# Decoder layer on one core: the empty rows of the expert dispatch table, written by GpSimd in runs of 16 rows

**Profiler page.** One profiled execution on the slowest core, in us unless ns is written; L12 is line 12 of the kernel. 1 busy time (PEld: TensorE's weight loads), 2 busy tenths in 40 slices (PEclk: granted clock), 3 DMA queues, 4 the chain that ended last, 5 costly groups with the idle time before them and its releaser, 6 DMA issues. The chain is left out here.

```text
span 1275.5 us, 16412 instructions
## 1 busy us (share of the span) xinstructions
PE 847.8 (66%) x4314; PEld 678.2 (53%) x4314; DVE 812.6 (64%) x2185; ACT 496.9 (39%) x932; POOL 556.0 (44%) x663
## 2 busy tenths in 40 slices
PE   2004639367666774998998279889888721999910
PEld 2002329133333563877776068778777721999910
DVE  1004946899999365788887456866677532555556
ACT  1005745354545332444443045443444201666600
POOL 0000003565766345777776320344344371566631
PEclk9557855587787755999999579788889755999965
DMA  5998037568562116434530400000000011222232
GB/s 135 212 210 146 17 66 227 169 177 203 150 206 60 34 34 115 83 67 91 98 74 1 145 1 1 1 18 17 16 14 14 15 34 55 60 79 74 66 116 82
DMA packets 116570, 107.89 MB, mean 85 GB/s; under 512 B 18640, under 2 KB 86147, under 8 KB 116496
## 3 DMA queue, kind: packets, MB, share of 16 engines
q1 hardware_dynamic: 65312, 77.80, 23.4%
q10 hardware_dynamic: 46640, 20.69, 9.4%
q0 software_dynamic: 4544, 8.54, 2.0%
HBM read 73.67 MB, written 34.24 MB: 85 GB/s over the span
## 5 line engine op out<-in xcount | busy, mean ns | idle before, releaser
L1226 POOL TENSOR_TENSOR xa_hid_lo<-xa_hid,xa_hid_hi 128x512 fp32r<-128x512 f32 x96 | 134.4, 1416 | 53.3 <-ACT xa_hid_hi L1156 53.1
L1156 ACT ACTIVATE xa_hid_hi<-xa_hid 128x512 fp32r<-128x512 f32 x128 | 79.9, 632 | 118.6 <-DVE xa_hid L1193 118.5
L1193 DVE SCALAR_TENSOR_TENSOR xa_hid<-xa_ps_h,xa_gates 128x512 f32<-128x512 f32 x128 | 85.3, 685 | 38.2 <-PE xa_ps_h L1101 29.9
L698 POOL TENSOR_TENSOR qs<-state,qrep 128x512 f32<-128x512 f32 x64 | 80.7, 1271 | 65.5 <-PE ps_o L751 36.9
L535 POOL TENSOR_TENSOR vT<-vT,sc_rb 128x512 f32 (+1 forms) x8 | 12.9, 1610 | 192.3 <-DVE sc_rb L551 192.3
L422 DVE SCALAR_TENSOR_TENSOR conv<-pad,taps,conv 128x512 f32<-128x512 f32 x56 | 38.5, 748 | 89.8 <-ACT conv L382 89.8
L2021 POOL DMA_INDIRECT mixed_scr<-mo_y,mo_where x78 | 76.8, 985 | 42.2 <-POOL mo_where L2018 30.3
L357 PE MATMUL ps_p<-xT,wT 128*128 128x512 f32 x48 | 31.4, 806 | 95.9 <-ACT xT L373 95.9
L762 PE MATMUL ps_g<-wsel,esel 128*16 128x512 f32 x64 | 42.9, 760 | 72.3 <-POOL wsel L706 72.3
L751 PE MATMUL ps_o<-qs,ident 128*128 128x256 f32 x256 | 85.7, 494 | 0.0
L751 PEld LDWEIGHTS ps_o<-qs,ident 128*128 128x128 f32 x256 | 60.1, 246 | 45.3 <-issue 33.5
(11 more groups left out here) (278 smaller groups left out, 2486.0 us busy)
## 6 DMA issues: line engine op xcount, KB each, us to landing
slots_scr<-empty_row ACTq DMA_DIRECT2D x16, 1122.0 KB, 17.6
krep<-k_scr SPq DMA_DIRECT2D x64, 256.0 KB, 4.4
qrep<-q_scr SPq DMA_DIRECT2D x64, 256.0 KB, 6.6
xa_gates<-gate_scr SPq DMA_DIRECT2D x8, 2048.0 KB, 14.9
mo_rows<-slots_scr SPq DMA_DIRECT2D x39, 132.0 KB, 2.3
mo_mixed<-mixed_scr SPq DMA_DIRECT2D x8, 512.0 KB, 4.2
xs<-in_x_dram SPq DMA_DIRECT2D x8, 256.0 KB, 2.8
k_scr<-kT SPq DMA_DIRECT2D x8, 256.0 KB, 9.8
```

What stands on the lines that cost most here:

```text
L698: nc.gpsimd.tensor_tensor(qs[hc % 2][:, :, t % HC, :], kept[t % 2][:], qrep[c % 2][:, :, t % CH, :], ALU.mult).then_inc(qs_made, 1)
L1156: nc.scalar.activation(hid_hi[m % NS][:], hid[m % NB][:], ACT.Identity).then_inc(high, 1)
L1193: nc.vector.scalar_tensor_tensor(out=hid[m % NB][:], in0=ps_h[m % NB][:], scalar=0.0, in1=gates[j][:, m // XC, :], op0=ALU.max, op1=ALU.mu ...
L1226: nc.gpsimd.tensor_tensor(hid_lo[m % NS][:], hid[m % NB][:], hid_hi[m % NS][:].bitcast(F32), ALU.subtract).then_inc(low_pool, 1)
```

**Old kernel.**

- time, median of 3 executions: 1276.5 us (1275.42 to 1278.27)
- time of the profiled execution: 1277.25 us
- its span: 1275.5 us
- mean granted TensorE clock: 0.783 of full
- busy: PE, PEld, DVE, ACT, POOL: 847.8, 678.2, 812.6, 496.9, 556.0 us
- queue q1 (hardware_dynamic): 65312 packets, 77.80 MB, 23.4%
- queue q10 (hardware_dynamic): 46640 packets, 20.69 MB, 9.4%
- queue q0 (software_dynamic): 4544 packets, 8.54 MB, 2.0%

**Task.**

```python
# first part: 64 sequences x 64 positions x 128
k = _short_conv(x @ Wk.T + bk, wk_conv, bk_conv)      # q and v in the same way
beta = sigmoid(x @ Wbeta.T + bbeta)
v = silu(v); k = k / (knorm + EPS); v = v / (knorm + EPS); q = q / (qnorm + EPS)
o = _delta_rule(q, k, v, beta)                        # a scan over the 64 positions
...
# last part: top 2 of 8 experts for each token
probs = softmax(t @ w_gate); tw, ti = top_k(probs, 2); tw = tw / sum(tw)
for e in range(8):
    we = sum(where(ti == e, tw, 0.0))
    out = out + we[:, None] * (gelu(t @ w1[e] + b1[e]) @ w2[e] + b2[e])
```

**Modification.** The 16 transfers on ACT's queue go. GpSimd fills a tile of 128 partitions x 16 rows at the start of the projection, and issues one transfer of 2048 rows for each of the 8 groups of the projection (once x of that group is turned), one for each of the 8 groups of the scaling, and one more at its end: 17 in all. In each a partition writes one run of 16 rows (8448 bytes). GpSimd's wait for them moves from the stage that scatters the rows to the end of the delta rule.

```diff
-BLANKS = 16
+WIDE = 16
+BLANKS = XROWS // (P * WIDE)
...
-            for name, shape in (("vT", [P, S, B]),
+            for name, shape in (("empty_rows", [P, WIDE, XCOLS]), ("vT", [P, S, B]),
...
-            nc.gpsimd.memset(w["empty_row"][:], 0.0).then_inc(made, 1)
-            pool.wait_ge(made, 4)
-            nc.gpsimd.memset(w["empty_row"][:, D:D + 1], NOWHERE).then_inc(w["row_made"], 1)
+            pool.wait_ge(made, 3)
...
+def blank_rows(eng, w, scr, i):
+
+    dst = dram_ap(scr["slots_scr"], i * P * WIDE * XCOLS, [[WIDE * XCOLS, P], [1, WIDE * XCOLS]])
+    eng.dma_start(dst, w["empty_rows"][:].rearrange("p n c -> p (n c)")).then_inc(w["blank"], 16)
+
...
 # project_stage
+        @block.gpsimd
+        def _(pool):
+            nc.gpsimd.memset(w["empty_rows"][:], 0.0).then_inc(w["row_made"], 1)
+            pool.wait_ge(w["row_made"], 1)
+            nc.gpsimd.memset(w["empty_rows"][:, :, D:D + 1], NOWHERE).then_inc(w["row_made"], 1)
+            pool.wait_ge(w["row_made"], 2)
+            for g in range(G):
+                pool.wait_ge(x_turned, g + 1)
+                blank_rows(pool, w, scr, g)
...
             act.sem_inc(first_tap, 3)
-            act.wait_ge(w["row_made"], 2)
-            rows = XROWS // BLANKS
-            for i in range(BLANKS):
-                dst = dram_ap(scr["slots_scr"], i * rows * XCOLS, [[rows // P * XCOLS, P], [XCOLS, rows // P], [1, XCOLS]])
-                act.dma_start(dst, w["empty_row"][:].unsqueeze(1).to_broadcast([P, rows // P, XCOLS])).then_inc(w["blank"], 16)
             act.wait_ge(zeroed, 2)
             copy_x(0, 0)
...
 # scale_stage
             pool.sem_inc(v_scaled, CREDIT)
-            all_groups(pool, group)
+            for c in range(NCH):
+                group(c, c % 2)
+                blank_rows(pool, w, scr, G + c)
+            blank_rows(pool, w, scr, G + NCH)
...
 # delta_stage, end of GpSimd's stream
+            pool.wait_ge(w["blank"], BLANKS * 16)
...
 # where the rows are scattered
-            pool.wait_ge(w["blank"], BLANKS * 16)
             twin(0)
```

More of the change, by code:

```diff
@@ L117, in decoder_layer @@
                                 ("slots_scr", [XROWS, XCOLS]), ("mixed_scr", [2 * NTOK, D]))}
-        for name, shape in (("ones", [P, P]), ("before", [P, P]), ("rank", [P, NE]), ("region", [P, NE]),
-                            ("empty_row", [P, XCOLS])):
+        for name, shape in (("ones", [P, P]), ("before", [P, P]), ("rank", [P, NE]), ("region", [P, NE])):
             w[name] = keep(name, shape)
@@ L222, in _ @@
                 nc.gpsimd.memset(w["region"][:, e:e + 1], float(e * NTOK))
-            nc.gpsimd.memset(w["empty_row"][:], 0.0).then_inc(made, 1)
-            pool.wait_ge(made, 4)
-            nc.gpsimd.memset(w["empty_row"][:, D:D + 1], NOWHERE).then_inc(w["row_made"], 1)
+            pool.wait_ge(made, 3)
             nc.gpsimd.affine_select(out=w["before"][:], in_=w["ones"][:], compare_op=ALU.is_gt, fill=0.0, base=0,
-                                    pattern=[[1, P]], channel_multiplier=-1).then_inc(w["row_made"], 1)
+                                    pattern=[[1, P]], channel_multiplier=-1).then_inc(made, 1)
             nc.gpsimd.affine_select(out=ident[:], in_=ident[:], compare_op=ALU.not_equal, fill=1.0, base=0,
```

**Estimate beforehand.** The prediction took the kernel, where the change acts, to be bound by ACT's queue waiting for the empty-row write: 1276.5 - 78.9 (stall gone) + 6 (transfers showing in the scaling) = 1203.6 us, predicted as 1204, likely between 1194 and 1219.

**After the run.** The edit saved 4.5% of the run time.

| | before | after |
|---|---|---|
| time, median | 1275.96 us (1275.12 to 1278.27, 4 executions) | 1219.78 us (1212.73 to 1224.45, 4 executions) |
| profiled execution | 1277.25 us | 1212.73 us |
| its span | 1275.5 us | 1211.0 us |
| mean granted TensorE clock | 0.783 | 0.804 |

The changed kernel takes 0.9552 of the time before (95% interval 0.9501 to 0.9603): 56.2 us less. The prediction said 1204 us with a range of 1194 to 1219. The median lies 15.8 us above the predicted time and 0.8 us above the range; the direction and three quarters of the size were right.

What follows compares the result with a forecast made beforehand.

Steps and rivals of the forecast that it cites:

- The stall goes in full: Ahead of ACT's first copy of x: without the wait for the write it starts at about 27.2 us, saving 78.9 us.
- The projection hides its share: In the projection, DMA busy 0.11: eight transfers (8.7 MB), one of 1.08 MB in 8 us, fit and cost nothing.
- The scaling hides most of its share: In the scaling: nine transfers (9.7 MB); six after the loads begin need 19 us, of which 6 us were counted.
- the upper end of its range: 1219 us, if the whole 19 us of the six transfers in the scaling show.
- GpSimd's issues fit its slack: In the scaling: GpSimd, busy 1.77 of 5 us, has room to issue the transfers.
- the feared case: Each of 17 transfers holds its queue and stage about 5.45 us: 93 us against 79 saved, ending at 1290 us.
- The clock of the scaling: In the scaling: PE's clock, 0.50, rises; needed only for the range's lower end, with no separate size given.
- the lower end of the range: 1194 us, if the scaling hides all of its transfers and PE's clock there rises from 0.50.

**Why the prediction was right in direction and 16 us too low.**

**The stall goes in full: right.** The prediction took ACT's 16 transfers for a stall of the whole kernel and gave 78.9 us for it. ACT's first copy moved from 106.13 to 27.65 us, 78.5 us sooner. The stall was DMA time: 18.4 MB in runs of 528 bytes went at 208 GB/s with the DMA engines full, and ACT waited 83.5 us on its own issue.

**The main cause.** The time fell because ACT, and the engines behind it, no longer wait for the write of the empty rows: its first copy starts 78.5 us sooner, and 54.5 us of that are left when the delta rule begins (231.55 us before, 177.02 after). The long runs are enough for nearly all of it. With the long runs alone, still issued from ACT's queue ahead of its first copy, the DMA engines moved 409 to 431 GB/s, ACT's wait shrank from 83.5 to 24.9 us, the delta rule began at 180.5 us, and the kernel took 0.9537 of the time before, against 0.9552 for the whole change; the instant puts it 3.5 us behind the whole change, which the difference of these two ratios does not resolve. With the new places alone, and runs of 528 bytes, the kernel took 0.9712. Moving the transfers to GpSimd starts ACT's first copy 20.2 us sooner than the long runs alone do (27.65 against 47.80 us), but 18.3 us of that are given back at the end of the scaling, where the wait is 23.8 us and not 5.5. In the kernels with runs of 528 bytes the source is also one row read again and again, in those with long runs 16 rows side by side; no run separates the two, so it is the long run with its tile of 16 rows that is shown. The Trainium skill, in the page Perfetto Trace Analysis, section DMA Optimizations, says that small DMAs, under 2 KB, have a significant overhead for each transfer, and that batching them into larger ones, of 4 or 8 KB for example, can raise the throughput. Here the small thing is the run inside a transfer of 1.1 MB, and the rates go the same way: 208 GB/s against 409 to 431.

**The projection hides its share: right.** Eight transfers cost DVE nothing: it was busy 7.88 of 8 us in a group, with 193 GB/s beside it. With all 17 in the projection, at up to 348 GB/s, DVE still had 19.58 of 20 us.

**The scaling hides most of its share: wrong, and the step that failed.** The prediction let three of the nine transfers go out ahead of the replicated loads, took the other six, 6.5 MB at 346 GB/s, for 19 us, and put 6 us of it on the path, because the first replicated loads land well ahead. In fact the wait before the delta rule grew from 2.22 to 23.84 us, by 21.6, more than the 19 us that the upper end of its range allowed. Only two transfers were issued ahead of the loads (at 119.5 and 124.6 us; the loads begin at 126.2). By an estimate, all nine, 9.7 MB at the 422 GB/s measured from 155 to 160 us, are 23 us. With the nine moved to the projection the wait was 5.8 us and the kernel took 0.9359 of the time before; with them in the delta rule it was 4.6 us and 0.9341. So the nine account for 18 to 19 of the 21.6 us.

Two things were misread. The delta rule's start was not set by the landing of its first loads but by the end of the stage, and that by SyncE's queue. In the kernel before, SyncE had issued its last store at 230.4 us, 1.7 us after DVE's last work, and the delta rule stage began 0.5 us later, so there was no slack to hide anything. And SyncE's issue did not run ahead of the DMA engines: its 32 replicated loads took 38.7 us to issue instead of 20.5, which is 18.1 of the 21.6 us, and the stores of five groups stood behind the last of them. With the second group's 16 loads issued after the scaling, the wait was 13.1 us and the kernel took 13.0 us less than the changed one timed beside it. That run does not tell the place of these loads in the queue from their 4.2 MB.

**GpSimd's issues fit its slack: right.** Each held it for 0.53 to 0.77 us, so the feared case, 5.45 us each, did not come. The nearest thing was seen with runs of 528 bytes issued at the same places, where GpSimd issued nothing for 24.9 us ahead of its last two transfers.

**The clock of the scaling: no gain.** PE stood at 0.50 of full, the lower of its two levels (1.2 GHz), in the scaling before and after, though it was busy 5.00 of 5 us; the prediction had left its rise to the lower end of the range.

**What is left.** With no empty row written in the scaling, the wait before the delta rule was still 4.6 to 5.8 us in three kernels, not 2.22, so 2.4 to 3.6 us of the added wait have another cause, and no run tells which. Between the first copy and the first store of k the changed kernel takes 2.3 us longer: ACT stands 10.9 us in the issue of four loads at the scaling's start where it stood 8.8. It does so too with all transfers ended in the projection, and no run tells why. The profiled pair differs by 10 us more than the 54.5; 9 of them are PE's clock in the attention stage, which came out at 0.87 and at 0.90 for the same program.

**What to carry to other kernels.**

Before moving a slow bulk write off a busy queue, make its runs long: here that alone, with a small tile of 16 rows, gave 51.0 of the 54.5 us. When bytes are spread over stages, add them to what the stage already moves and to the queue that ends the stage. Here a stage with the DMA engines full, and with SyncE's queue ending 1.7 us after the engines, hid little of it, while a projection at 0.11 of the DMA time took all 18.4 MB with VectorE as busy as before. The start of a stage is read from the last issue of every queue before it, not from the loads that the next stage needs first, and a row that names PE's sequencer as the releaser asks for a look at the other queues.

**What the runs showed of the hardware.**

- With runs of 8448 bytes written from SBUF to device memory, the DMA engines moved 409 to 431 GB/s for 40 us on end (30 to 70 us of the kernel with long runs from ACT's queue), a little of it loads of x. The Trainium skill, in the page DMA: Bandwidth & Descriptors, section Where 436 GB/s comes from, gives 435 GB/s as the ceiling of the fabric, and these rates stay under it. It also says that for transfers between device memory and SBUF the memory side, about 358 GB/s, binds; this core, alone at work, moved more than that, and the measurement decides.
- The same bytes in runs of 528 bytes, read from one repeated row, went at 208 GB/s from ACT's queue and, mixed with loads, at 218 GB/s from GpSimd's. The packets differ: ACT's queue wrote the rows in some 35,000 packets, GpSimd's in some 4,600. So neither the number of packets nor the queue sets this rate.

The counts are differences of the queues' rows: 46640 - 11568 for ACT's queue, with the 46640 of the kernel before, and 9168 - 4544 for GpSimd's. First the kernel with short runs from GpSimd, then the one with long runs from ACT's queue:

```profile
q0 software_dynamic: 9168, 26.92, 8.8%
q10 hardware_dynamic: 11568, 2.31, 1.5%
```

```profile
q10 hardware_dynamic: 14016, 20.69, 5.1%
q0 software_dynamic: 4544, 8.54, 2.1%
```

- ACT's queue took more bytes ahead when the runs were long: all 17 long transfers were issued after 22 us with the write about half done, so some 9 MB were still to be written, while with short runs ACT was held until 106 us of a write that ended at about 114 us, some 1.7 MB. Both are estimates, from 208 GB/s and from 409 to 431 GB/s.
